# A fused attention and expert kernel: new order of transfers per chunk and of the drain, 71 expert steps, first scores by 512-column matmuls

## The diff under test

- Sync queue: x of chunk T+3 is loaded in slot 1 of a chunk (before: slot 4, behind the images, the keys and v). v is loaded in slot 3, the queries in slot 4. The store of a finished batch moves one slot later.
- VectorE: the statistics of a batch are taken behind the fourth maximum, their mean in the next slot; one offset is also moved. ScalarE normalises one slot later.
- Drain: for slots after the last group, the sums, the result and the row terms of a batch move from GpSimd to VectorE; the last two batches have row buffers of their own, and the row numbers a ring of 4 (before 2).
- Expert stage: 71 steps (before 72). The 16 loads of x for the end, before all in one run ahead of the second four tiles, now go two behind each of the next eight tiles.
- First scores: a unit was one head (two 256-column matmuls, one per query block, and a mask); it is now one query block times the keys of two heads (one 512-column matmul and a mask of two pieces). The maxima are written to match.

```diff
-STEPS = -(-(TOPK * TOK + NE * (TR - 1)) // (4 * TR)) * 4
+STEPS = TOPK * TOK // TR + NE - 1
...
+        def token_rows(B):
+            return h2_rows[:, B % 2, :, :, :] if B < NB - 2 else spare_rows[B - NB + 2]
...
+                if farther and s == 1:
+                    load_x_at(T + 3, 1 - par)
...
+                if soon and s == 3:
+                    load_v(T + 1, 1 - par)
                 if soon and s == 4:
                     write_image(T + 1, 1)
                     read_keys(T + 1, 1 - par)
-                    load_v(T + 1, 1 - par)
-                if soon and s == 5:
                     read_queries(T + 1, 1 - par)
...
-                if farther and s == 4:
-                    load_x_at(T + 3, 1 - par)
...
-            for t in range(CHUNKS):
-                sp.dma_start(fin_x[:, t, :, :], x_mid_wide[t]).then_inc(s_fx, 16)
             sp.wait_ge(s_pv, GROUPS)
             for half in range(2):
                 for u in range(SU):
                     tile_load(1 + half, u)
+                    for t in range(2 * (SU * half + u), 2 * (SU * half + u) + 2):
+                        sp.dma_start(fin_x[:, t, :, :], x_mid_wide[t]).then_inc(s_fx, 16)
...
+                if j == 3 and G >= GROUPS and live(B - 1, NB):
+                    head_sums(dve, B - 1)
...
+                    if G >= GROUPS:
+                        result(dve, B - 2)
...
+                if j == 3 and G >= GROUPS and live(B - 2, NB):
+                    row_terms(dve, B - 2)
...
-                dve.tensor_reduce(row_max[:, g % 2, h, :], pS1[h % 2][:, :].rearrange("p (k j) -> p k j", k=NBLK),
+                dve.tensor_reduce(row_max[:, g % 2, PAIR * pair:PAIR * pair + PAIR, k], pS1[u % 2][:, :].rearrange("p (h j) -> p h j", h=PAIR),
...
-                    after(pe, s_red, HG * G + h - 1)
-                    for k in range(NBLK):
-                        pe.matmul(pS1[h % 2][:, k * S:(k + 1) * S], q_pack[:, par, s, k * P:(k + 1) * P],
-                                  k_diag[:, par, h, s, :], start=(k == 0), stop=False, skip_group_check=True)
-
-                    pe.matmul(pS1[h % 2][:, P:P + NBLK * P], identb[:, :], neg[:, :, :].rearrange("p k j -> p (k j)"),
+                    after(pe, s_red, HG * G + u - 1)
+                    pe.matmul(pS1[u % 2][:, :], q_pack[:, par, s, k * P:(k + 1) * P], k_diag[:, par, PAIR * pair:PAIR * pair + PAIR, s, :],
+                              start=True, stop=False, skip_group_check=True)
+
+                    pe.matmul(pS1[u % 2][:, :].rearrange("p (h j) -> p h j", h=PAIR)[:, :, (1 - k) * P:(2 - k) * P], identb[:, :],
+                              neg[:, k, :].unsqueeze(1).broadcast_to([P, PAIR, P]),
```

More of the change, by code:

```diff
@@ L51 @@
 PARTS = 3
+PAIR = HG // NBLK
 QROWS = PARTS * D
@@ L55 @@
 FIN = 4
+RING = 4
 DVE_SILU, DVE_WEIGHTS, DVE_COLUMNS, DVE_MOD, DVE_ROWS, DVE_LATE = 4, 10, 14, 16, 22, 24
@@ L80, in over_steps @@
 def over_steps(eng, step):
-    bodies = STEPS // SU
+    bodies = -(-STEPS // SU)
     for u in range(SU):
@@ L219, in build @@
         row_f = sb("row_f", [P, NBLK, TOPK])
-        row_i = sb("row_i", [P, 2, NBLK, TOPK], I32)
+        row_i = sb("row_i", [P, RING, NBLK, TOPK], I32)
         gate_sum = sb("gate_sum", [P, NBLK])
@@ L266, in build @@
         fin_gb = probs[:, :, :, :].rearrange("p a h n -> p (a h n)").rearrange("p (b e) -> p b e", e=E)[:, 0:CHUNKS, :]
+        spare_rows = [t[:, 0:TOPK * NBLK * ROW].rearrange("p (e k w) -> p e k w", e=TOPK, k=NBLK) for t in (
+            x_in[:, :, :, :].rearrange("p n a e -> p (n a e)"), compact[:, :, :, :, :].rearrange("p n c g r -> p (n c g r)"))]
+        def token_rows(B):
+            return h2_rows[:, B % 2, :, :, :] if B < NB - 2 else spare_rows[B - NB + 2]
         s_ld = sem("s_ld")
@@ L407, in rows_of, with head_sums @@
             return ap[bass.ds(i, n)]
+        def head_sums(eng, B):
+            eng.wait_ge(s_mkcp, B + 1)
+            eng.wait_ge(s_e, B + 1)
+            for k in range(NBLK):
+                e_k = e_shift[:, B % 2, :].rearrange("p (n k) -> p k n", k=NBLK)[:, k, :]
+                eng.tensor_tensor(o_tmp[:, k, :, :], o_mask[:, B % 2, k, :, :],
+                                  e_k.unsqueeze(2).broadcast_to([P, H, NV]), ALU.mult).then_inc(s_f1, 1)
+            eng.wait_ge(s_f1, NBLK * (B + 1))
+            eng.wait_ge(s_tocp, GB * (B + 1))
+            rows = o_rows[:, B % 2, :, :, :].rearrange("p k h v -> p (k h v)")
+            eng.tensor_tensor(rows, rows, o_tmp[:, :, :, :].rearrange("p k h v -> p (k h v)"), ALU.add).then_inc(s_f2, 1)
@@ new lines, in row_terms @@
+        def row_terms(eng, B):
+            eng.wait_ge(s_n2, NBLK * (B + 1))
+            eng.wait_ge(s_cs, 16 * (B + 1))
+            eng.tensor_tensor(h2f[:, :, :], h2f[:, :, :], cs_all[:, 1, :].unsqueeze(1).broadcast_to([P, NBLK, E]),
+                              ALU.mult).then_inc(s_m2, 1)
+            eng.wait_ge(s_m2, B + 1)
+            if B < NB - 2:
+                after(eng, s_sc, 16 * NBLK * TOPK * (B - 1))
+            eng.tensor_tensor(token_rows(B)[:, 0, :, 0:E], h2f[:, :, :],
+                              cs_all[:, 0, :].unsqueeze(1).broadcast_to([P, NBLK, E]), ALU.add).then_inc(s_h2, 1)
+            after(eng, s_id, 2 * B)
+            eng.tensor_copy(token_rows(B)[:, :, :, E], token_id[:, :, :]).then_inc(s_id, 1)
+            eng.wait_ge(s_id, 2 * B + 1)
+            eng.tensor_scalar(token_id[:, :, :], token_id[:, :, :], float(TOPK * S), None, ALU.add).then_inc(s_id, 1)
@@ new lines, in result @@
+        def result(eng, B):
+            b = B % 2
+            eng.wait_ge(s_den, B + 1)
+            rd = rden[:, b, :, :].rearrange("p k h -> p (k h)")
+            after(eng, s_fin, B)
+            after(eng, s_h2, B)
+            eng.tensor_tensor(o_att[:, :, :].rearrange("p k (h d) -> p (k h) d", d=D),
+                              o_rows[:, b, :, :, 0:D].rearrange("p k h d -> p (k h) d"),
+                              rd.unsqueeze(2).broadcast_to([P, NBLK * H, D]), ALU.mult).then_inc(s_f3, 1)
+            eng.wait_ge(s_f3, B + 1)
+            eng.wait_ge(s_xr[b], 32 * (B // 2 + 1))
+            eng.tensor_tensor(o_att[:, :, :], o_att[:, :, :],
+                              ga_all[:, b, :].unsqueeze(1).broadcast_to([P, NBLK, E]), ALU.mult).then_inc(s_f4, 1)
+            eng.wait_ge(s_f4, B + 1)
+            after(eng, s_st[b], 16 * (B // 2))
+            eng.tensor_tensor(x_new[:, b, :, :], o_att[:, :, :], x_res[:, b, :, :], ALU.add).then_inc(s_fin, 1)
@@ L553, in slot @@
                     B = GB * it + g // GB - 2
+                    apart(sp, s_fin, B + 1)
+                    sp.dma_start(rows_of(x_mid_tok, B).rearrange("b p k e -> p (b k) e"),
+                                 x_new[:, B_par(g), :, :]).then_inc(s_st[B_par(g)], 16)
                     apart(sp, s_h2, B)
@@ L565, in slot @@
                                      rows_of(mod_rows, B - 1)[:, 2, :].to_broadcast([P, E])).then_inc(s_xr[q], 16)
[L566 to L569, removed]
             def B_par(g):
@@ L605, in _ @@
                     tile_load(it, u)
+            for u in range(STEPS % SU):
+                tile_load(STEPS // SU, u)
             for q in range(2):
-                sp.wait_ge(s_ysc[q], 16 * NBLK * STEPS // 2)
+                sp.wait_ge(s_ysc[q], 16 * NBLK * ((STEPS + 1 - q) // 2))
             for t in range(CHUNKS):
@@ L689, in _, with scatter_rows @@
             clear_keys(1)
+            def scatter_rows(B, k):
+                apart(pool, s_row, B + 1)
+                apart(pool, s_gate, B + 1)
+                apart(pool, s_dup, B + 1)
+                apart(pool, s_id, 2 * B + 1)
+                for e in range(TOPK):
+                    pool.indirect_dma_start(x_expert[:, :], bass.IndirectOffsetOnAxis(ap=row_i[:, B % RING, k, e:e + 1], axis=0),
+                                            token_rows(B)[:, e, k, :], None).then_inc(s_sc, 16)
             def slot(it, g):
@@ new lines, in slot @@
+                B, j = GB * it + g // GB, g % GB
+                if G < GROUPS and j in (1, 2) and live(B - 4, NB):
+                    scatter_rows(B - 4, j - 1)
+                if G == GROUPS:
+                    scatter_rows(B - 4, 0)
+                if GROUPS <= G and j == 3 and live(B - 4, NB - 1):
+                    for k in range(1 if B == NB else 0, NBLK):
+                        scatter_rows(B - 4, k)
+                if j == 3 and B - 4 == NB - 2:
+                    for k in range(NBLK):
+                        scatter_rows(NB - 1, k)
@@ L775, in _ @@
+                if G < GROUPS:
+                    if j == 3 and live(B - 1, NB):
+                        head_sums(pool, B - 1)
+                    if j == 3 and live(B - 2, NB):
+                        row_terms(pool, B - 2)
+                    if j == 0 and live(B - 2, NB):
+                        result(pool, B - 2)
             over_groups(pool, slot)
@@ L927, in gate_inverse, with gates @@
```

(61 more changed lines are left out.)

## The program it belongs to

```python
h = layernorm(x) * (1 + ca) + sa                 # x: (32, 256, 128) fp32
q, k, v = (h @ W.T + b for each)                 # 16 heads of width 8
scores = where(|window of 128|, q k^T, 0) * scale
x = x + ga * (softmax(scores) @ v)
h = layernorm(x) * (1 + cb) + sb
gate = softmax(h @ w_gate.T); keep the top 2 of 8 experts
x = x + gb * sum over the 2 of gate_e * (gelu(h W1_e + b1_e) W2_e + b2_e)
```

## Where the time went without the edit

| profiled execution (its own time 1185.57 us, span 1183.6 us) | us from the start | PE busy | granted clock |
|---|---|---|---|
| attention, chunks with preparation of later ones | 60 to 400 | 300.27 of 340 | 0.94 |
| the same, later | 400 to 730 | 301.13 of 330 | 0.96 |
| last chunk, nothing left to prepare | 775 to 790 | 14.20 of 15 | 1.00 |
| drain | 805 to 820 | 2.39 of 15 | 0.61 |
| table | 830 to 838 | 0.28 of 8 | 0.50 |
| expert stage, in its middle | 900 to 1000 | 100.00 of 100 | 1.00 |
| end | 1110 to 1183 | 56.76 of 73 | 0.93 |

### Profiler output for the unedited kernel

The page is one execution under the profiler, slowest core; times in us unless marked ns, Lnnn a source line. Parts: engine busy times, 40 slices in busy tenths (PEclk is TensorE's granted clock), DMA queues, the critical chain, the costliest instruction groups (busy, mean ns, idle before and its releaser), DMA issues.

```text
span 1183.6 us, 26492 instructions
## 1 busy us (share of the span) xinstructions
PE 1016.0 (86%) x7939; PEld 789.9 (67%) x7939; DVE 719.8 (61%) x2383; ACT 688.6 (58%) x1715; POOL 716.0 (60%) x991
## 2 busy tenths in 40 slices
PE   4388798898989988989889899992489999999967
PEld 2366576676666766767667677771379988888942
DVE  3356576776676767757767677762645555555525
ACT  3167575676766766767767677772235555555510
POOL 9125376686766866767768677777335555555530
PEclk9589898999988989989999999996689999999989
DMA  3779765747567466475674675511532222222238
GB/s 88 163 166 243 159 126 138 142 129 146 122 152 145 121 120 148 135 152 110 158 149 126 121 151 151 90 37 36 183 99 66 68 71 65 69 69 65 62 127 322
DMA packets 334587, 147.72 MB, mean 125 GB/s; under 512 B 212650, under 2 KB 298228, under 8 KB 334484
## 3 DMA queue, kind: packets, MB, share of 16 engines
q1 hardware_dynamic: 323284, 124.24, 46.7%
q0 software_dynamic: 8704, 17.97, 4.5%
q10 hardware_dynamic: 2496, 4.23, 0.9%
HBM read 81.06 MB, written 65.26 MB: 124 GB/s over the span
## 4 chain that ended last, share of the span: by engine, by line
POOL 39%; issue 30%; DMA 12%; PE 8%; DVE 4%; SPq 3%; ACT 1%; DVEq 1%; POOLq 1%; ACTq 0%
POOL x_expert L724 10%; DMA y_token<-y_out,dest 7%; POOL probs L704 7%; POOL probs L702 5%; POOL o_tmp L734 2%; POOL rstd L638 2%; POOL h2f L769 2%; POOL h_rows L750 2%; POOL x_res L773 2%; POOL h2f L746 2%; PE pO L1567 2%; DMA fin_y<-y_token 2%; POOL h2f L764 2%; POOL y_token L786 1%; ACT y_out L1313 1%
## 5 line engine op out<-in xcount | busy, mean ns | idle before, releaser
L786 POOL DMA_INDIRECT y_token<-y_out,dest x144 | 155.1, 1077 | 146.3 <-issue 78.5
L993 DVE TENSOR_REDUCE row_max<-pS1a 128x2 f32<-128x512 f32 x256 | 174.7, 682 | 69.3 <-PE pS1a L1402 68.7
L702 POOL TENSOR_SCALAR_AFFINE_SELECT probs<-probs 128x512 f32<-128x512 f32 x128 | 92.7, 724 | 203.4 <-ACT probs L1233 202.2
L993 DVE TENSOR_REDUCE row_max<-pS1b 128x2 f32<-128x512 f32 x256 | 174.1, 680 | 47.7 <-PE pS1b L1402 46.8
L1399 PE MATMUL pS1a<-k_diag,q_pack 128*128 128x256 f32 x512 | 135.7, 348 | 62.5 <-DVE row_max L993 45.0
L1233 ACT ACTIVATE probs<-pS2a 128x512 f32<-128x512 f32 x256 | 153.4, 599 | 54.9 <-PE pS2a L1414 50.4
L1233 ACT ACTIVATE probs<-pS2b 128x512 f32<-128x512 f32 x256 | 155.0, 606 | 30.5 <-PE pS2b L1414 30.2
L1399 PEld LDWEIGHTS pS1a<-k_diag,q_pack 128*128 128x128 f32 x512 | 82.4, 200 | 115.6 <-DVE row_max L993 59.4
L724 POOL DMA_INDIRECT x_expert<-h_rows,row_i x128 | 131.7, 1029 | 35.5 <-issue 35.5
L1567 PEld LDWEIGHTS pO<-w_ring,hidT 128*128 128x128 f32 x1152 | 138.8, 195 | 19.0 <-issue 17.7
L1567 PE MATMUL pO<-w_ring,hidT 128*128 128x128 f32 x1152 | 146.5, 281 | 4.9 <-DVE y_sum L1149 4.9
(11 more groups left out here) (219 smaller groups left out, 2169.4 us busy)
## 6 DMA issues: line engine op xcount, KB each, us to landing
images<-high SPq DMA_DIRECT2D x64, 256.0 KB, 2.3
k_diag<-images SPq DMA_DIRECT2D x64, 192.0 KB
q_pack<-images SPq DMA_DIRECT2D x64, 192.0 KB
xs<-x_expert SPq DMA_DIRECT2D x72, 130.0 KB, 2.4
flats<-flat SPq DMA_DIRECT2D x32, 256.0 KB, 6.2
compact<-flats SPq DMA_DIRECT2D x128, 64.0 KB, 2.8
images<-low SPq DMA_DIRECT2D x32, 256.0 KB, 2.1
fin_y<-y_token SPq DMA_DIRECT2D x16, 512.0 KB, 5.5
```

The source lines that it names most:

```text
L702: pool.affine_select(out=pr[:, :, P:2 * P], in_=pr[:, :, P:2 * P], compare_op=ALU.is_ge, fill=0.0, base=0, pattern=[[0, HG], [-1, P]], cha ...
L786: pool.indirect_dma_start(y_token[:, :], bass.IndirectOffsetOnAxis(ap=dest[:, (u - 1) % SU, k:k + 1], axis=0), y_out[:, (u - 1) % 2, k, :] ...
L993: dve.tensor_reduce(row_max[:, g % 2, h, :], pS1[h % 2][:, :].rearrange("p (k j) -> p k j", k=NBLK), AX_X, ALU.max).then_inc(s_red, 1)
```

## Timing with the edit

Change in run time: -5.9%.

The changed kernel takes 1110.87 us (median of 4 runs, 1108.41 to 1112.77) against 1181.55 us before (4 runs, 1175.41 to 1184.22): ratio 0.9408, 95% interval 0.9366 to 0.9449. The profiled executions differ by 77.0 us of span (1183.6 and 1106.6), more than the medians' 70.7, since the one before was above the timed runs (1185.57 us) and the one after the shortest of its four.

A forecast was written before the change was run, and what follows sets the result against it. The prediction held that no attention engine is full and waits hold the slots together. Savings of 44 + 3 + 8 + 6 + 4 = 65 us gave 1115 us, leaned to 1113 for the clock, range 1084 to 1143.

The forecast's parts named there:

- The wait for x: Attention, once a chunk: x issued in slot 1 lands long before it is wanted, saving about 44 us, TensorE's share.
- The 512-column scores: Attention's first scores: same columns with fewer weight loads, and VectorE's short waits for scores; 0 to 8 us, taken as 3.
- The drain: After attention: own buffers for the last batches and VectorE in GpSimd's place should save 8 us.
- The end's loads: Start of the expert stage: spreading the run of 16 loads, behind which one tile arrives late, saves about 6 us.
- one step of 72: Expert stage: one step fewer of 72 in some 290 us is worth 4 us.
- The clock: TensorE in attention: a steadier engine may keep its clock, 0.94 to 0.96 there; leaned from 1115 to 1113 us.
- The way to slower: Sync queue: v ahead of images and keys delays the next chunk's keys, 15 stalls, about 1205 us; chance of slower 0.03.

## Afterwards

### Why the prediction was right, and where it fell short

The main cause is one wait. Before, the x of a later chunk was issued in slot 4 of each chunk's eight (a slot is one round of the software pipeline), behind images, keys and v in the sync engine's in-order queue, and VectorE needed it in slot 5; it stood 53.1 us for it over 13 chunks, and TensorE's scores stood behind VectorE's maxima. Moving that load to slot 1 and nothing else took the old kernel from 1185.61 to 1145.50 us, 40 of the 71 us that the whole change gave (ratios to the kernel before 0.9669 and 0.9408); putting it late in the changed kernel, behind the queries too, gave 1217.76 us, with 105.8 us of the same wait.

- **The wait for x, forecast at 44 us.** Right in mechanism, close in size: moved alone it gave 40 us in the times and 41.2 in attention (737.6 to 696.4). Not all of the 53.1 us came off the end: with x early, ScalarE's wait for the compact operand (q and k read back through DRAM) rose from 6.9 to 33.2 us. The Trainium skill, "DMA: Bandwidth & Descriptors", section "Rules for kernel authors", advises to issue a DMA early and to wait for it late; the trace agrees, 53.1 us against none.
- **The 512-column scores, forecast at 3 us.** With one head a unit put back, attention took 684.4 us instead of 680.1, but the median chunk 42.6 instead of 42.5: between 1 and 4 us, too little for the whole times to show. Half the score matmuls saved little where the columns are the same: TensorE's modelled busy time on them is 247.1 us with one head a unit (132.2 + 114.9, granted clock 0.98) and 244.2 with the new units (131.5 + 112.7, clock 0.99). The forecast read VectorE's waits for scores as 53.7 us; that row is one of the two score buffers, the other has 46.3, and the two did not shrink (100.0 before, 108.5 after).
- **The term that was missing.** The sum gave attention 47 us; it gave back 57.5. The step that failed is the count of terms: the prediction took the moves of statistics, offset and normalising inside the slots for nothing, and the queue's other moves for a risk alone. Its own trace had a row for the first: TensorE stood 16.0 us, in 14 waits, behind maxima ahead of the second score buffer, and only the first buffer's 44.1 us were counted. With x early alone these waits were still 14.7 us, in the changed kernel 0.5, and 14.8 again with the old order inside the slots. Put back alone, that order gave an attention of 690.2 us (10.1 more), 6 us of it steady (43.0 us a chunk against 42.5). With the old order VectorE stands ahead of a maximum for GpSimd's batch result (15.8 us) and for the layer's scale from GpSimd (15.1 us); in the changed kernel neither is among the waits, though VectorE's wait for GpSimd's sums of a batch is longer there (22.9 us against 6.9), and TensorE's wait for the shift made of the maxima rose from 3.4 to 14.5 us. So these two waits of TensorE together fell by only 3.2 us; what made the rest of the gain is not shown.
- **What stays open in attention.** Between x early alone (696.4) and the whole change (680.1) lie 16.3 us. The old slot order (10.1), the queue's other moves (684.2, 4.1 more) and the scores (4.3) add up to 18.5, but they are not equally well shown. With the old slot order every chunk is longer: the shortest of the third to thirteenth takes 42.9 us, and 43.0 with x early alone, against 42.5. With the queue's other moves or the scores put back the median stays at 42.5 and 42.6 us, and a few chunks of the one trace are longer, up to 44.8; one of 43.4 stands even where the code of attention is that of the changed kernel. So some 6 us are the slot order's; that the other two are worth 4 us each is not shown.
- **The drain, forecast at 8 us: 9.1 in the trace** (37.4 to 28.3). It was not undone by itself. The two traces with the old drain have 37.4 and 36.7 us, the six with the new one 28.2 to 28.6. All of it lies ahead of the last batch's row terms (22.1 to 13.0 us from the last values; 15.3 from there to the first tile in both). A batch's sums and products over 256 columns took GpSimd 0.62 to 0.73 us each in the old drain and take VectorE 0.41 to 0.43. The Trainium skill, "GPSIMD Engine Reference", section "4.1 Engine selection", calls GpSimd about 2 times slower than VectorE for such work with two inputs; the trace has 1.5 to 1.7 times.
- **The end's loads, forecast at 6 us, and one step of 72, forecast at 4.** In one run the loads cost the expert stage 6.8 us (293.7 against 286.9). The forecast took a tile's 6.81 us for lateness; it was its time from issue to landing, where the median tile took 2.4, and TensorE's wait for that tile is 3.7 us when the loads are put back in one run. So the number came out partly by luck. The step was not measured alone: with the loads in one run, 72 steps took 299.4 and 297.8 us in two traces and 71 took 293.7, so 4.1 to 5.7.
- **The clock.** The prediction leaned 2 us on a steadier TensorE. The granted clock in attention rose from 0.96 to 0.99, and to 0.99 as well with x early alone; with x late it was 0.91. With x early alone the same matmuls kept TensorE busy 650.97 us instead of 664.26. How much of these 13.3 us reached the end no run separates from the waits.
- **The way to slower, v ahead of images and keys, did not come.** With v's old place and the rest of the queue's old order attention was 4.1 us longer, not shorter. Its price of 1205 us was the forecast of 1115 and 15 times 6; as its words have it, 6 us a chunk more than was saved, it would have been 90 us above the kernel before.

The forecast of 1113 us came so close to 1110.87 also by luck: the terms summed to 65 us, 67 with the clock, the two traces show 77, and the medians, which decide, 70.7. Attention's terms lacked 10.5 us, the drain's 1.1 and the expert stage's 2.5; 2.2 were lost up to the first values, and the two traces lie 6.3 us further apart than the medians.

### What to carry to other kernels

Look for the wait that comes once per outer round and ask where its transfer stands in the issuing queue, not only how long the transfer is: here one line moved three slots was worth 40 us, and the same line late, behind the queries too, cost attention 112.6. Work that waits for another engine is worth trying behind the operation on which the critical engine depends. To price a reorder, count each row of the critical engine's waits, small ones and both buffers: here waits of 1.1 to 1.3 us per chunk ahead of a maximum went with 6 to 10 us of attention. And look where such a wait goes: most of this one came back ahead of the next operation.

### What the runs showed that was not expected

- The late load does not cost in proportion to slots: issued behind the queries as well, x landed 9.0 us after its issue, behind images, keys and v 5.9, and in slot 1 3.1 (medians over two to three loads of a stretch). The wait per chunk went from 4.1 (53.1 / 13) to 8.1 us (105.8 / 13).
- The wait cost more than its length in the changed kernel: 112.6 us of attention for 105.8 us of wait, where the kernel before gave back only 41.2 for 53.1. TensorE's clock was at 0.91 there instead of 0.99, and its modelled busy time 663.76 us instead of 642.51 for the same matmuls; that this is the reason was not tested.
- The drain now ends with GpSimd's scatters of the last rows, 0.95 to 1.28 us and 0.30 us of issue each, and a last transfer of 2.27 us. VectorE's table of tiles ends 0.5 us before that transfer lands (774.8 and 775.3 us); before, the table came last (839.6).
